# Layer 0's first chunks as float32 products, reordered loads, and layer 2's identity on TensorE

## The edit

Chunks 0 and 1 of layer 0 (DIRECT = 2) are multiplied as plain float32, without a cast or a subtraction; the right half of chunk 0, which holds no diagonal, comes first and lands with its part of x (512 KB), its left half after it. x comes in three loads instead of two, the index table, bias and mask are loaded by SyncE between the weights, and the first loads wait for earlier ones. The low-rank products come after five chunks. In layer 2 GpSimd no longer folds the identity into the chunks; TensorE adds the input with a product by an identity of 128 columns for each chunk (32 in all), and ScalarE casts a chunk as soon as it lands.

```diff
-            sp.dma_start(raw[:, (KT - 2) * TOK:KT * TOK + FEATS], first).then_inc(w_in[0], 16)
+            at = (KT - 2) * TOK
+            sp.dma_start(raw[:, at:at + FEATS], first[:, 0:FEATS]).then_inc(w_in[0], 16)
+            sp.dma_start(raw[:, at + FEATS:at + FEATS + BANK], first[:, FEATS:FEATS + BANK]).then_inc(first_left_in, 16)
+            sp.dma_start(index_in_sb, index).then_inc(index_in, 16)
             load(1)
-            sp.dma_start(x_raw(2, KT), xt).then_inc(x_in, 16)
-            load(*range(2, 10))
+            load_x(1)
+            sp.wait_ge(w_in[0], 16)
+            load(2)
+            sp.wait_ge(first_left_in, 16)
+            load_x(2)
+            sp.wait_ge(w_in[1], 16)
+            load(3)
+            sp.dma_start(bias_in_sb[:, :], bias).then_inc(bias_in, 16)
+            sp.dma_start(mask_sb[:, :], mask).then_inc(mask_in, 16)
+            sp.wait_ge(w_in[2], 16)
+            load(*range(4, 10))
...
 # GpSimd
-            fold(0)
+            fold(0, 1)
             pool.wait_ge(index_ready, 1)
             gather_a(0, 0)
             gather_a(0, 1)
-            fold(1)
+            fold(2)
             gather_a(0, 2)
             gather_a(0, 3)
-            fold(2)
-            gather_b(0)
             fold(3)
             gather_w3(0)
             gather_w3(1)
-            fold(4, 5)
+            fold(4)
+            gather_b(0)
+            fold(5)
...
-            fold_w2(0)
-            load_w2(4)
-            load_w2(5)
-            fold_w2(1)
...
-            for pair in range(10, PAIRS2):
+            for pair in range(4, PAIRS2):
                 load_w2(pair)
-                fold_w2(pair - 2)
             for chunk in SINGLES:
                 load_single(chunk)
-            fold_w2(PAIRS2 - 2)
-            fold_w2(PAIRS2 - 1)
-            fold(*SINGLES)
...
 # VectorE
             fills()
+            dve.wait_ge(ident_ready, 1)
+            nc.vector.tensor_copy(ident_split[:, :], ident[:, :]).then_inc(ident_cast, 1)
             gather_indices()
-            first_upper()
             take_x(0)
-            weights(0, 1)
             take_x(1)
...
-            weights(4, 5)
+            weights(4)
             lora_a(0)
+            weights(5)
             lora_b(0)
+            take_low(0)
             weights(6)
-            take_low(0)
+            mix_matrices()
             weights(7, 8)
-            mix_matrices()
...
 # TensorE
+            def direct0(k):
+                pe.wait_ge(*landed(k))
+                for n in (1, 0):
+                    if n == 0:
+                        pe.wait_ge(folded, k + 1)
+                    for t in range(TILES):
+                        x_part = x_raw(0, 2)[:, k * TOK + t * P:k * TOK + (t + 1) * P]
+                        op = nc.tensor.matmul(y0_ps(t, n), x_part, direct_cols(k, n), start=k == 0, stop=False)
+                op.then_inc(w0_used, 1)
...
+            def keep_input(b, k):
+
+                n, at = [(n, k * P - cols.start) for n, cols in enumerate(PARTS[b]) if cols.start <= k * P < cols.stop][0]
+                nc.tensor.matmul(y2_ps(b, n)[:, at:at + P], x2[:, k, b].rearrange("p s r -> p (s r)"),
+                                 ident_split[:, :], start=False, stop=False)
...
+                    if k > 0:
+                        keep_input(b, k)
                     pe.wait_ge(w_lo, converted(FIRST2 + b * KT + k))
                     for part in (HI, LO):
+                        if (k, part) == (0, LO):
+                            keep_input(b, k)
...
-            for k in range(6):
+            for k in range(DIRECT):
+                direct0(k)
+            for k in range(DIRECT, 5):
                 layer0(k, range(TILES))
             low_products(0, xs)
-            layer0(6, range(TILES))
+            for k in (5, 6):
+                layer0(k, range(TILES))
             layer0(7, (0,))
```

More of the change, by code:

```diff
@@ L42 @@
 X_PARTS = ((0, 2), (2, 4), (4, KT))
+DIRECT = 2
 FIRST1 = KT
@@ L75, in converted @@
 def converted(chunk):
-    return chunk + 1
+    return chunk + 1 - DIRECT
 def build(nc, first, xt, wa, w2, a0, a1, b0, b1, w3, bias, index, mask, out):
@@ L86, in sem @@
             return ctx.enter_context(nc.semaphore(name))
+        BANKS = [slice(n * BANK, (n + 1) * BANK) for n in range(NB)]
         raw = sb("raw", [P, KT * TOK + RAWS * FEATS], F32)
@@ L119, in build @@
         w3_mix = sb("w3_mix", [P, TILES, P], F32)
-        ident = sb("ident", [P, P], F32)
+        ident_split = sb("ident", [P, P], F32R)
+        ident = sb("ident_plain", [P, P], F32)
         ones = sb("ones", [P, P], F32)
@@ L141, in build, with direct_cols, diagonal @@
         w2_single = w2.rearrange("r (h n) -> (r h) n", h=2)
[L143 to L147, removed]
+        def direct_cols(chunk, n):
+            return raw_chunk(chunk)[:, BANKS[n if chunk > 0 else 1 - n]]
+        def diagonal(chunk):
+            at = chunk % KT * P + (BANK if chunk == 0 else 0)
+            return raw_chunk(chunk)[:, at:at + P]
         index_in, mask_in, bias_in = sem("index_in"), sem("mask_in"), sem("bias_in")
-        x_in = sem("x_in")
+        first_left_in = sem("first_left_in")
+        x_in = [sem(f"x_in{n}") for n in range(1, len(X_PARTS))]
         w_in = [sem(f"w_in{n}") for n in range(FIRST2)]
@@ L157, in build @@
         index_step, index_ready = sem("index_step"), sem("index_ready")
-        ident_zero, ident_ready = sem("ident_zero"), sem("ident_ready")
+        ident_zero, ident_ready, ident_cast = sem("ident_zero"), sem("ident_ready"), sem("ident_cast")
         mix_zero, ones_ready, fills_ready = sem("mix_zero"), sem("ones_ready"), sem("fills_ready")
-        folded, w2_folded, w3_ready = sem("folded"), sem("w2_folded"), sem("w3_ready")
-        x_hi, x_lo, first_hi = sem("x_hi"), sem("x_lo"), sem("first_hi")
+        folded, w3_ready = sem("folded"), sem("w3_ready")
+        x_hi, x_lo = sem("x_hi"), sem("x_lo")
         w_hi, w_lo = sem("w_hi"), sem("w_lo")
@@ L175, in build @@
         y2_done, moved, out_ready, stored = sem("y2_done"), sem("moved"), sem("out_ready"), sem("stored")
-        BANKS = [slice(n * BANK, (n + 1) * BANK) for n in range(NB)]
         PARTS = [BANKS] * (B - 1) + [[slice(0, BANK // 2), slice(BANK // 2, BANK), BANKS[1]]]
@@ L211, in landed @@
             return w2_in[n % PAIRS_IN], 16 * (n // PAIRS_IN + 1)
-        def upper_made(chunk):
-            return (w_hi, chunk) if chunk > 0 else (first_hi, 1)
         def used(eng, chunk):
@@ L249, in place_biases, with load_x @@
                                  bias_split[layer * KT:(layer + 1) * KT, part].bitcast(F32)).then_inc(bias_rows, 16)
-            sp.dma_start(raw[:, (KT - 2) * TOK:KT * TOK + FEATS], first).then_inc(w_in[0], 16)
-            load(1)
-            sp.dma_start(x_raw(2, KT), xt).then_inc(x_in, 16)
-            load(*range(2, 10))
+            def load_x(n):
+                first_k, end = X_PARTS[n]
+                sp.dma_start(x_raw(first_k, end), xt[:, first_k * TOK:end * TOK]).then_inc(x_in[n - 1], 16)
+            at = (KT - 2) * TOK
+            sp.dma_start(raw[:, at:at + FEATS], first[:, 0:FEATS]).then_inc(w_in[0], 16)
+            sp.dma_start(raw[:, at + FEATS:at + FEATS + BANK], first[:, FEATS:FEATS + BANK]).then_inc(first_left_in, 16)
+            sp.dma_start(index_in_sb, index).then_inc(index_in, 16)
+            load(1)
+            load_x(1)
[9 more added lines that the diff above has]
+            load(*range(4, 10))
             place_biases(0)
@@ L288, in fold @@
                 for chunk in chunks:
[L289 to L299, removed]
+                    pool.wait_ge(*((first_left_in, 16) if chunk == 0 else landed(chunk)))
+                    diag = diagonal(chunk)
+                    nc.gpsimd.tensor_tensor(diag, diag, ident[:, :], ALU.add).then_inc(folded, 1)
             def load_w2(pair):
@@ L377, in take_x @@
                 first_k, end = X_PARTS[n]
-                act.wait_ge(*((w_in[0], 16) if n == 0 else (x_in, 16)))
+                act.wait_ge(w_in[0] if n == 0 else x_in[n - 1], 16)
                 nc.scalar.copy(xs[:, first_k:end, HI], x_raw(first_k, end).rearrange("p (k n) -> p k n", n=TOK)).then_inc(
@@ L384, in weights @@
                     if chunk < FIRST2:
-                        act.wait_ge(folded, converted(chunk))
+                        act.wait_ge(folded, chunk + 1)
                     else:
-                        act.wait_ge(w2_folded, (chunk - FIRST2) // 2 + 1 + (chunk == SINGLES[1]))
+                        act.wait_ge(*landed(chunk))
                     used(act, chunk - UPPERS)
@@ L435, in move_out @@
                                    y2_ps(b, n)[other_half(b)]).then_inc(moved, 1)
-            act.dma_start(index_in_sb, index).then_inc(index_in, 16)
             take_x(0)
-            act.dma_start(bias_in_sb[:, :], bias).then_inc(bias_in, 16)
-            act.dma_start(mask_sb[:, :], mask).then_inc(mask_in, 16)
-            weights(1)
             take_x(1)
@@ L446, in _ @@
```

(20 more changed lines are left out.)

## The computation

```python
# x: (32, 64, 1024); L0, L1: shared weight (1024x1024), bias, and a rank-16 pair A, B per batch
x = x + (x @ W0.T + b0 + scale[id0] * ((x @ A0[id0].T) @ B0[id0].T))
x = x + (x @ W1.T + b1 + (x @ A1[id1].T) @ B1[id1].T)
x = x + einsum('bsi,boi->bso', x, W2[id2])      # a 1024x1024 matrix per batch
x = x + einsum('bct,bcd->bdt', x, W3[id3])      # a 64x64 matrix per batch, over the rows
```

## The kernel as it stood

| | before |
|---|---|
| time, median of 3 | 114.6 us |
| the profiled execution: its time, its span | 115.06 us, 113.3 us |
| spans of the eight cores | 107.5 to 113.3 us |
| busy share PE / DVE / ACT / POOL | 86 / 78 / 58 / 60% |
| bytes moved, mean rate | 28.61 MB, 253 GB/s |

### Profiler output for the unedited kernel

How to read it: one execution, slowest core, us unless ns; L and a number is a source line. 1 busy time by engine, 2 the same in 40 slices (tenths; PEclk the granted TensorE clock), 3 DMA queues, 4 the chain that set the end, 5 groups by cost and what they waited for, 6 DMA issues and landing times.

```text
span 113.3 us, 1449 instructions; the slowest of 8 cores (107.5 to 113.3 us)
## 1 busy us (share of the span) xinstructions
PE 97.1 (86%) x522; PEld 83.3 (74%) x522; DVE 88.0 (78%) x104; ACT 66.1 (58%) x84; POOL 68.0 (60%) x68
## 2 busy tenths in 40 slices
PE   4706999999995898999999999999999994488950
PEld 4605778878883687989999999888888882266840
DVE  5118249479289999899999999699999927399960
ACT  4020537198096554999971954599756515799140
POOL 2017898988964998862409075589698998530000
PEclk9995579999999999999999999999999999975599
DMA  2899999997999999999999948099999959814044
GB/s 46 249 261 282 311 312 271 263 330 215 268 318 256 275 357 351 325 310 333 333 367 315 321 119 344 3 263 350 275 324 286 321 153 366 289 62 93 0 93 93
DMA packets 6119, 28.61 MB, mean 253 GB/s; under 512 B 1032, under 2 KB 1152, under 8 KB 4192
## 3 DMA queue, kind: packets, MB, share of 16 engines
q0 software_dynamic: 2928, 17.89, 48.8%
q1 hardware_dynamic: 2928, 10.51, 30.8%
q10 hardware_dynamic: 256, 0.12, 0.6%
HBM read 27.45 MB, written 1.05 MB: 252 GB/s over the span
## 4 chain that ended last, share of the span: by engine, by line
PE 62%; DVE 17%; POOL 8%; DMA 6%; issue 2%; ACT 2%; DVEq 0%
PE psum L737 19%; PE psum L664 17%; PE psum L717 14%; DVE lower L515 9%; PE psum L721 7%; POOL raw L270 7%; DMA a_stage<-index 6%; PE psum L672 3%; DVE raw L590 2%; POOL raw L299 1%; DVE raw L573 1%; PE psum L702 1%; ACT upper L389 1%; PE psum L733 1%; PE psum L732 1%
## 5 line engine op out<-in xcount | busy, mean ns | idle before, releaser
L515 DVE TENSOR_TENSOR lower<-raw,upper 128x1024 fp32r<-128x1024 f32 x48 | 60.5, 1305 | 12.1 <-ACT upper L389 11.6
L389 ACT CAST upper<-raw 128x1024 fp32r<-128x1024 f32 x47 | 47.0, 1051 | 20.9 <-POOL raw L299 11.8
L270 POOL DMA_INDIRECT raw<-w,index_sb x17 | 26.5, 1558 | 16.3 <-PE psum L721 13.8
L737 PE MATMUL psum<-upper,xs 128*128 128x512 f32 (+1 forms) x72 | 22.3, 401 | 4.1 <-DVE lower L515 4.1
L664 PE MATMUL psum<-upper,xs 128*128 128x512 f32 x64 | 18.3, 430 | 4.6 <-DVE upper L510 4.6
L737 PE MATMUL psum<-lower,xs 128*128 128x512 f32 (+1 forms) x72 | 21.3, 387 | 0.0
L737 PEld LDWEIGHTS psum<-upper,xs 128*128 128x128 f32 x72 | 13.9, 211 | 7.8 <-DVE lower L515 3.8
L664 PEld LDWEIGHTS psum<-upper,xs 128*128 128x128 f32 x64 | 13.3, 212 | 8.1 <-ACT xs L379 4.8
L292 POOL TENSOR_TENSOR raw<-raw,ident 128x128 f32<-128x128 f32 x18 | 10.2, 572 | 11.5 <-DMA raw<-first 6.5
L737 PEld LDWEIGHTS psum<-lower,xs 128*128 128x128 f32 x72 | 14.3, 207 | 2.4
L299 POOL TENSOR_TENSOR raw<-raw,ident 128x256 f32<-128x256 f32 x15 | 14.5, 973 | 1.8 <-DMA raw<-w,index_sb 1.6
(11 more groups left out here) (61 smaller groups left out, 82.3 us busy)
## 6 DMA issues: line engine op xcount, KB each, us to landing
raw<-wa SPq DMA_DIRECT2D x15, 512.0 KB, 6.9
raw<-first SPq DMA_DIRECT2D x1, 768.0 KB, 7.1
raw<-xt SPq DMA_DIRECT2D x1, 768.0 KB, 10.5
out<-raw SPq DMA_DIRECT2D x3, 256.0 KB, 2.9
raw<-w,index_sb POOLq DMA_INDIRECT x17, 8.9
out<-raw SPq DMA_DIRECT2D x2, 128.0 KB, 2.2
a_stage<-a,index_sb POOLq DMA_INDIRECT x8
b_lo<-bias_split SPq DMA_DIRECT2D x5, 4.0 KB
```

The source lines that it names most:

```text
L270: return nc.gpsimd.indirect_dma_start(out=to, out_offset=None, in_=table, in_offset=bass.IndirectOffsetOnAxis(ap=index_sb[0:rows_in, colum ...
L389: nc.scalar.copy(split(chunk, HI), raw_chunk(chunk)).then_inc(w_hi, 1)
L515: nc.vector.tensor_tensor(split(chunk, LO), raw_chunk(chunk), split(chunk, HI), ALU.subtract).then_inc(w_lo, 1)
L737: return nc.tensor.matmul(y2_ps(b, n), x2[:, k, b].rearrange("p s r -> p (s r)"), split(FIRST2 + b * KT + k, part)[:, PARTS[b][n]], start= ...
```

## Expected

The slowest core was taken as bound until 31 us by what TensorE may start on, then by VectorE, nearly always busy. Gains of 3.5 and 1.5 us off 114.6 gave 109.6 us, range 106.5 to 113.2.

## On the chip

New time over old: 1.059, so slower.

The change makes the kernel slower: 121.58 us median (10 executions, 120.35 to 125.83) against 114.60 us, a ratio of 1.059 with a 95% interval of 1.047 to 1.071. The profiled execution took 120.62 us, its slowest core 118.4 us.

A forecast was written before the change was run, and what follows sets the result against it.

The forecast's parts named there:

- VectorE's later queue, and with it layers 0 and 1, 3 to 4 us earlier: Layers 0 and 1: VectorE sheds two subtractions of 1.3 us and one cast, low products come sooner; 3 to 4 us earlier.
- predicted: near 7: Layer 0: TensorE starts chunk 0 in float32 without conversion near 7 us, 2.4 us earlier, when 512 KB have landed.
- the 4.6 us reckoned from products of 128 columns: Layer 0: a direct chunk costs 4.6 us against 3.5 us for twelve products; two lose 2.2 us of TensorE.
- predicted: 25 to 26: Layer 0: the low products come after five chunks, near 25 to 26 us instead of 29.
- 1 to 2 us at the end: Layer 2: GpSimd loses its folds of 0.75 us, between landing and conversion and ahead of later gathers; worth 1 to 2 us.
- 3.8 us of TensorE for the identity products that hide in its idle time: Layer 2: 32 products of 128 columns at 0.12 us add 3.8 us, mostly into TensorE's idle time.
- the 7.8 us: Layer 2: TensorE's idle time, taken as 7.8 us waiting for VectorE, into which the added products mostly go.
- The way to the other side that I named: Layer 2: identity products cost 0.29 us each, 9.3 us together, TensorE bounds it; 117 us. Slower by over 1%: 0.06.

## Review

### Why the prediction was wrong

The prediction was 109.6 us, with 0.86 for faster; the kernel takes 121.6 us instead of 114.6.

**The main cause, which the prediction did not have at all, is TensorE's clock.** The first two weight chunks of layer 0 are multiplied as soon as they land, so TensorE works on real data from 4.7 to 6.2 us on, where it used to be quiet after its warm-up (to 7.3 to 9.45 us, the last on the slowest core). In each of the 14 executions of the result whose clocks are recorded at least one pair of neighbouring cores then has a mean granted clock near 0.82; in the profiled one it falls from 1.00 to 0.81 of 2.4 GHz between 10 and 14 us and, but for 3.4 us at 0.50 on one core, stays there to the end. Of the kernel before, none of 33 executions on three chips had such a pair. At 0.81 layers 1 and 2 take 67.5 us instead of 59.7, and a kernel on eight cores is as slow as its slowest pair. With the float32 start taken out alone, no core dropped in 11 executions and the kernel took 114.6 us against 115.2 before; on the same chip a kernel that kept the float32 start but not the identity products had such a pair in 3 of 5 executions. Where the changed kernel itself had no such pair, in four executions on two chips, it took 115.06 us (before: 115.31) and 112.97 to 116.33 us (before: 114.82). So the clock is the whole loss, as far as four executions show it. The Trainium skill ("TensorE: Matmul & The Clock Gate", Part 1) describes a peak-current limiter at 13/16 of 2.4 GHz, 1.95 GHz, that takes a whole die once a third core on it runs dense matmuls, and holds it while the load lasts. The level, 0.81, and its staying agree with the traces; they show pairs of cores instead of a die, and the kernel before keeps TensorE of all eight cores busy at 1.00 from 44 to 90 us (45.9 of the 46 us or more on each); here the measurement decides. The prediction took every duration from rows of before and had no term for a clock that changes with the new start.

**The float32 form is not needed for it; early dense work is enough.** 40 float32r products in the same place, with no float32 one, brought the 0.81 in 3 of 4 executions (124.3 us); 8 float32 products moved to 27 us brought it in none of 10 (115.6 us). With zeros as the stationary operand 2 of 7 executions had it. How often it comes differs from series to series: the changed kernel had it in 14 of 14 executions of the result, 4 of 5 on a second occasion, and 1 of 4 on a third, on another chip. Whether the chip decides this is open, and so is why TensorE's busy start at 5 us does it and one at 7 to 9 us does not: an earlier start, a shorter pause behind the warm-up and an earlier full rate came together in these runs.

**"VectorE's later queue, and with it layers 0 and 1, 3 to 4 us earlier": this step failed at full clock too.** TensorE began at 4.7 to 6.2 us (predicted: near 7). Two direct chunks took 8.3 to 9.1 us on the cores where nothing interrupted them (predicted: 9.2), but that agreement is luck: for about the first 3 us of it TensorE ran at half rate. At full rate a float32 product of 512 columns took 0.86 us, two weight loads 0.43 us apart, so a direct chunk costs 3.4 us and not the 4.6 us reckoned from products of 128 columns. The low-rank products began at 24.5 us (predicted: 25 to 26). But VectorE's correction of them started at 31.3 us in the median of the cores at full clock, not at the 27.5 to 28.5 us that 3 to 4 us off 31.49 would give. ScalarE has to move them for it, and in ScalarE's order the casts of the B rows come first; the change had moved the gather of these rows behind those of W3: it was issued at 20.6 us and landed at 27.3, with two casts behind. With that gather put back alone, the correction came about 2 us earlier and layer 1 at 43.0 to 44.4 us instead of 45.9, the level of before (43.5). The prediction followed one thing that the correction waits for and took the other as ready. Part of the rest is an order: chunk 6's subtraction, 1.2 us, came ahead of the correction before, in time in which VectorE then waited, and comes behind it now. And TensorE's early start is worth little there: without it layer 1 starts only 0.5 us later (46.4 us), and 9.2 us of added products ahead of layer 1 moved it by 1.5 us and left a full-clock execution at 114.81 us. Loads also wait for one another now (chunk 3 is issued at 8.6 us and lands at 15.9); what that costs was not measured.

**"1 to 2 us at the end" for the folds, and 3.8 us of TensorE for the identity products that hide in its idle time: right in mechanism, and both sizes too cautious.** Layer 2 fell from 36.3 to 33.0 us at full clock, 3.3 us. The products cost 0.06 us each in the chain at full clock, 2 us together (predicted: 3.8). The idle time into which they were to go was misread: the 7.8 us add the waits of weight loads to those of the products in the same gaps, and the products of the slowest core before were idle for 4.1 us (us, times, longest):

```profile
PE psum L737 <- DVE lower L515: 4.1, 4, 1.7
PEld psum L737 <- DVE lower L515: 3.8, 4, 2.1
```

The prediction also had no term for what these gaps do to the clock: it stood at 0.50 from 100.7 to 107.5 us on that core, and at 1.00 through layer 2 with the identity product. With the folds put back alone, the products of one core were idle for 3.9 us of layer 2 again, the clock was at 0.50 for 3.4 us behind that, and the two executions in which no core was held at 0.81 took 118.3 and 118.5 us. What layer 2 won is nearly all given back by the 2.4 us by which layer 1 starts later.

**The way to the other side that I named, identity products at 0.29 us each, did not happen.** The time did end on that side, for another reason.

### What to carry to other kernels

A change that fills TensorE's first idle microseconds can cost its clock for the rest of the kernel on some cores: look at the clock and span of every core, over several executions and, where possible, several chips, before any row of the slowest core is explained. Before an earlier producer is booked as a gain, list all that its consumer waits for and where each of these was moved. A small product on an engine that idles in that stage is a good trade for work ahead of a conversion, but count the idle time of the products alone, by stretch: here it was 4 us, where a sum over weight loads and products said 8.

### What the runs showed of the hardware

- The clock drops in pairs of neighbouring cores (0-1, 2-3, 4-5, 6-7), one to four pairs at a time, to 0.81, which is neither 1.2 nor 2.4 GHz; in the profiled execution cores 2 and 3 fell at 10.4 and 10.2 us, cores 6 and 7 at 13.1 and 13.7 us. TensorE slows by less than the clock: 59.7 us of products became 67.5 us, a factor of 1.13, where 1/0.81 would be 1.23.
- After a pause of TensorE the clock can stand at 0.50, 1.2 GHz. On core 4 before it fell at 8.6 us, when TensorE had run nothing since 4.9 us, and was back at 1.00 at 15.4 us; it fell again at 100.7 us, behind two gaps of 1.6 and 1.7 us, and three products of 256 columns then took 1.05 us instead of 0.64.
- In the first 10 us the recorded clock is 1.00 though TensorE runs at half rate. The weight loads of the float32 products on core 4 (timeline of the changed kernel; start, us) are 0.85 us apart up to 9.5 us and 0.43 us apart from 10.1 us on, with PEclk 1.00 throughout:

```profile
6.91 0.33 PEld L645 LDWEIGHTS psum<-raw 128*128 128x128 f32 x1 [0.52 <-issue]
...
7.76 0.33 PEld L645 LDWEIGHTS psum<-raw 128*128 128x128 f32 x1 [0.52 <-issue]
...
10.11 0.19 PEld L645 LDWEIGHTS psum<-raw 128*128 128x128 f32 x1 [0.31 <-issue]
10.54 0.19 PEld L645 LDWEIGHTS psum<-raw 128*128 128x128 f32 x1 [0.24 <-issue]
```
- A float32r product of 128 columns adds 0.06 us at full clock between products of 512 columns, a quarter of the 0.24 us of one of those (24 of them took 5.70 us before). A float32 product of 512 columns takes 0.86 us.
